# Attention product of a graph layer with its features on the partitions, and a transpose back

### Which function is being tuned?

```python
def _L1_gnn_ref(x, adj, W, a):
    Wh = jnp.einsum('bnf,hfd->bhnd', x, W)              # 4 heads, 64 features each
    ei = jnp.einsum('bhnd,hd->bhn', Wh, a1)
    ej = jnp.einsum('bhnd,hd->bhn', Wh, a2)
    e = ei[:, :, :, None] + ej[:, :, None, :]
    e = jnp.where(e > 0, e, ALPHA * e)
    e = jnp.where(adj[None, None] > 0, e, MASK_VAL)
    att = jax.nn.softmax(e, axis=-1)
    h = jnp.einsum('bhij,bhjd->bhid', att, Wh)          # the attention product
    h = h.transpose(0, 2, 1, 3).reshape(B, N, H * hs)
    return jax.nn.elu(h)

h = jnp.maximum(_layernorm(x, axis=-1), 0.0)
x = x + _L1_gnn_ref(h, adj, L1_gnn_W, L1_gnn_a)
```

### What does the change do?

`v_l1` makes `wh` stationary (64 columns) and `bpt1` moving (128 columns), so that two heads fill the 128 partitions of the bank. `copy_nodes` adds 1 to `wh`; an attention row sums to 1, so the bank holds z + 1. `b_e` takes exp(bank - 1). `elu` writes max(min(exp(z), 1), z + 1), which is elu(z) + 1, into `bE`. A new TensorE step `y_l1` transposes `bE` back into an own bank, and a new VectorE step adds it to `x`. The lists of TensorE, ScalarE, VectorE and GpSimd and both tables are new; they are left out here.

```diff
+                  {"1x": 1, "1f": 1, "1h": 1, "1s": 2, "1p": 2, "1v": 1, "1y": 1, "2x": 1, ...
-                "bE": lambda: [(S["b_full"], at(u, 1, 0))], ...
+                "bE": lambda: [full("1y", u)], ...
...
                     psum = claim("1v", u)
-                    for g in range(G):
-                        for h in range(HEADS):
-                            off = g * F + h * HD
-                            last = nc.tensor.matmul(psum[:, off:off + HD], tile("bpt1", u, g)[:, h * N:(h + 1) * N], cols(tile("wh", u), G)[:, g, h * HD:(h + 1) * HD],
-                                                    start=True, stop=True)
+                    for c in range(FC):
+                        for g in range(G):
+                            for i in range(2):
+                                h = 2 * c + i
+                                last = nc.tensor.matmul(psum[i * HD:(i + 1) * HD, c * T + g * N:c * T + (g + 1) * N], cols(tile("wh", u), G)[:, g, h * HD:(h + 1) * HD],
+                                                        tile("bpt1", u, g)[:, h * N:(h + 1) * N], start=True, stop=True)
                     last.then_inc(J["1v"].full, 1)
+
+                def y_l1(u):
+                    pe.wait_ge(*taken("1v", u))
+                    psum = claim("1y", u)
+                    transposes(psum, [cols(tile("bE", u), FC)[:, c, g * N:(g + 1) * N] for g in range(G) for c in range(FC)]).then_inc(J["1y"].full, 1)
...
                 def copy_nodes(u):
...
-                    nc.scalar.activation(tile("wh", u), bank("1h", u)[:, :], ACT.Copy).then_inc(J["1h"].taken, 1)
+                    if u == 0:
+                        act.wait_ge(ident_ready, 2)
+                    nc.scalar.activation(tile("wh", u), bank("1h", u)[:, :], ACT.Identity, bias=plus1[:, :]).then_inc(J["1h"].taken, 1)
...
                 def b_e(u):
-                    nc.scalar.activation(tile("bE", u), bank("1v", u)[:, :], ACT.Exp).then_inc(S["b_e"], 1)
+                    nc.scalar.activation(tile("bE", u), bank("1v", u)[:, :], ACT.Exp, bias=minus1[:, :]).then_inc(S["b_e"], 1)
...
                 def b_stats(u, l):
-                    dve.wait_ge(*(taken("y0", u) if l == 1 else (S["b_full"], at(u, 1, 0))))
+                    dve.wait_ge(*(taken("y0", u) if l == 1 else taken("1y", u)))
...
                 def elu(u):
 
                     dve.wait_ge(S["b_e"], at(u, 1, 0))
-                    nc.vector.scalar_tensor_tensor(out=flat(x[u]), in0=bank("1v", u)[:, :], scalar=0.0, in1=flat(x[u]),
-                                                   op0=ALU.max, op1=ALU.add).then_inc(J["1v"].taken, 1)
-                    dve.wait_ge(*taken("1v", u))
-                    nc.vector.scalar_tensor_tensor(out=flat(x[u]), in0=tile("bE", u), scalar=1.0, in1=flat(x[u]), op0=ALU.min, op1=ALU.add).then_inc(S["b_full"], 1)
+                    nc.vector.scalar_tensor_tensor(out=tile("bE", u), in0=tile("bE", u), scalar=1.0, in1=bank("1v", u)[:, :], op0=ALU.min, op1=ALU.max) \
+                        .then_inc(J["1v"].taken, 1)
+
+                def y_l1(u):
+                    dve.wait_ge(*full("1y", u))
+                    nc.vector.tensor_tensor(flat(x[u]), bank("1y", u)[:, :], flat(x[u]), ALU.add).then_inc(J["1y"].taken, 1)
```

More of the change, by code:

```diff
@@ L16 @@
 BANK_JOBS = (
[22 rows of a table removed]
[19 rows of a table added]
 )
 PAGE_TILES = (
[53 rows of a table removed]
[54 rows of a table added]
 )
 ROW_PAIRS = (
-    "brow:0:0 brow:2:0 brow:4:0 brow:6:0",
-    "brow:1:0 brow:3:0 brow:5:0 brow:7:0",
+    "brow:1:0 brow:3:0 brow:6:0 brow:7:0",
+    "brow:0:0 brow:2:0 brow:4:0 brow:5:0",
 )
@@ L153, in gnn_stack_kernel @@
                                           ((0, HC), (HC, FC), (HC + FC, FC), (HC + 2 * FC, FC), (HC + 3 * FC, FC * 2 * HEADS)))
-        minus1, minus2, carrier = sb("minus1", [P, 1]), sb("minus2", [P, 1]), sb("carrier", [P, 1])
+        plus1, minus1, minus2, carrier = sb("plus1", [P, 1]), sb("minus1", [P, 1]), sb("minus2", [P, 1]), sb("carrier", [P, 1])
         eps_t, pow_t = sb("eps_t", [P, G]), sb("pow_t", [P, G])
@@ L261, in gnn_stack_kernel @@
         J.update({name: Job("j" + name, n) for name, n in
-                  {"1x": 1, "1f": 1, "1h": 1, "1s": 2, "1p": 2, "1v": 1, "2x": 1, "2q": 1, "2k": 1, "2h": 1, "2s": 2, "2p": 2, "2v": 1, "2y": 1,
+                  {"1x": 1, "1f": 1, "1h": 1, "1s": 2, "1p": 2, "1v": 1, "1y": 1, "2x": 1, "2q": 1, "2k": 1, "2h": 1, "2s": 2, "2p": 2, "2v": 1, "2y": 1,
                    "3x": 1, "3g": 1, "3h": 1, "3s": 1, "3p": 1, "3y": 1}.items()})
@@ L299, in ends @@
                 "bf": lambda: [full("1s", u, 1)], "wh": lambda: [full("1v", u)], "bz1": lambda: [full("1p", u, k)], "bpt1": lambda: [full("1v", u)],
-                "bE": lambda: [(S["b_full"], at(u, 1, 0))], "bin2": lambda: [full("2q", u), full("2k", u), full("2h", u)],
+                "bE": lambda: [full("1y", u)], "bin2": lambda: [full("2q", u), full("2k", u), full("2h", u)],
                 "bq": lambda: [full("2s", u, 1)], "bk": lambda: [full("2s", u, 1)], "vv": lambda: [full("2v", u)],
@@ L715, in _ @@
-                y_c(4); p_c(6); y_c(5); p_c(7); y_c(6); y_c(7)
+                warm(0, 0); warm(0, 1); xt(0); warm(0, 2); m1(0, 0); m1(0, 1); xt(1); m1(1, 0); m1(1, 1); h1(0, 0); h1(0, 1); xt(2); h1(1, 0); s1(0)
+                xt(3); h1(1, 1); m1(2, 0); p(0, 0); xt(4); m1(2, 1); v1(0, 0); s1(1); v1(0, 1); m1(3, 0); m1(3, 1); fold(0, 0); h1(2, 0); m2(0, 0)
+                m2(0, 1); p(1, 0); h1(2, 1); v1(1, 0); h2(0); v1(1, 1); h1(3, 0); s2(0); s1(2); h1(3, 1); xt(5); p(0, 1); m2(1, 0); v2(0); s1(3)
@@ new lines, in _ @@
+                m2(1, 1); xt(6); m1(4, 0); y0(0); p(2, 0); h2(1); v1(2, 0); p(3, 0); v1(2, 1); v1(3, 0); v1(3, 1); bx(0, 1); s2(1); m1(4, 1)
+                nodes(0, 1); f_l1(0); m2(2, 0); p(1, 1); m2(2, 1); v2(1); h1(4, 0); y0(1); s_l1(0, 0); s_l1(0, 1); h1(4, 1); m1(5, 0); h2(2)
+                m1(5, 1); m2(3, 0); bx(1, 1); bp(0, 1, 0); bp(0, 1, 1); m2(3, 1); s2(2); v_l1(0); f_l1(1); h1(5, 0); y_l1(0); xt(7); s1(4); h2(3)
+                s_l1(1, 0); p(2, 1); s_l1(1, 1); m1(6, 0); v2(2); bx(0, 2); p(4, 0); m1(6, 1); v1(4, 0); s2(3); v1(4, 1); qk(0, "2q"); y0(2)
@@ new lines, in _ @@
+                qk(0, "2k"); h1(5, 1); bp(1, 1, 0); s_l2(0); nodes(1, 1); bp(1, 1, 1); s1(5); bx(2, 1); nodes(0, 2); p(3, 1); v_l1(1); m1(7, 0)
+                m1(7, 1); y_l1(1); f_l1(2); v2(3); nodes(2, 1); fold(0, 1); bx(1, 2); y0(3); bp(0, 2, 0); bp(0, 2, 1); m2(4, 0); v_l2(0); m2(4, 1)
+                s_l1(2, 0); s_l1(2, 1); qk(1, "2q"); bx(3, 1); qk(1, "2k"); p(5, 0); y_l2(0); f_l1(3); s_l2(1); v1(5, 0); h2(4); v1(5, 1); h1(6, 0)
+                bp(2, 1, 0); bp(2, 1, 1); s_l1(3, 0); s_l1(3, 1); nodes(1, 2); s2(4); v_l1(2); h1(6, 1); y_l1(2); nodes(3, 1); p(4, 1); h1(7, 0)
@@ new lines, in _ @@
+                bx(2, 2); bp(1, 2, 0); v2(4); x_c(0); qk(2, "2k"); qk(2, "2q"); bp(1, 2, 1); s1(6); y0(4); m2(5, 0); m2(5, 1); s_l2(2); nodes(2, 2)
+                bp(3, 1, 0); bp(3, 1, 1); bx(4, 1); v_l2(1); p(6, 0); h2(5); f_l1(4); v_l1(3); h1(7, 1); s2(5); y_l1(3); bp(2, 2, 0); v1(6, 0)
+                v1(6, 1); g_c(0); s_l1(4, 0); s_l1(4, 1); bx(3, 2); y_l2(1); s1(7); bp(2, 2, 1); s_c(0); qk(3, "2k"); qk(3, "2q"); p(5, 1); v_l2(2)
+                s_l2(3); v2(5); bp(4, 1, 0); nodes(3, 2); nodes(4, 1); bp(4, 1, 1); y0(5); m2(6, 0); v_l1(4); p(7, 0); m2(6, 1); y_l2(2); y_l1(4)
@@ new lines, in _ @@
+                bx(5, 1); v1(7, 0); x_c(1); v1(7, 1); h_c(0); f_l1(5); bx(4, 2); h2(6); bp(3, 2, 0); qk(4, "2k"); qk(4, "2q"); bp(3, 2, 1)
+                s_l1(5, 0); s_l1(5, 1); s2(6); nodes(5, 1); m2(7, 0); s_l2(4); p(6, 1); v_l2(3); v2(6); nodes(4, 2); m2(7, 1); y0(6); g_c(1)
+                y_l2(3); h2(7); bp(5, 1, 0); bx(6, 1); bp(5, 1, 1); x_c(2); bp(4, 2, 0); s_c(1); s2(7); v_l1(5); f_l1(6); h_c(1); y_l1(5)
+                bp(4, 2, 1); nodes(6, 1); s_l1(6, 0); s_l1(6, 1); p(7, 1); v_l2(4); p_c(0); v2(7); bx(5, 2); h_c(2); x_c(3); y_l2(4); g_c(2); y0(7)
@@ new lines, in _ @@
+                qk(5, "2k"); bp(6, 1, 0); bp(6, 1, 1); qk(5, "2q"); v_l1(6); bx(7, 1); nodes(5, 2); y_l1(6); s_c(2); f_l1(7); s_l2(5); g_c(3)
+                bx(6, 2); h_c(3); x_c(4); qk(6, "2q"); s_l1(7, 0); s_l1(7, 1); qk(6, "2k"); nodes(6, 2); bp(5, 2, 0); s_l2(6); s_c(3); y_c(0)
+                bp(5, 2, 1); nodes(7, 1); bp(7, 1, 0); bp(7, 1, 1); v_l2(5); bp(6, 2, 0); v_l1(7); g_c(4); y_l1(7); bp(6, 2, 1); y_l2(5); v_l2(6)
+                s_c(4); bx(7, 2); y_l2(6); qk(7, "2k"); qk(7, "2q"); x_c(5); p_c(1); s_l2(7); nodes(7, 2); h_c(4); g_c(5); bp(7, 2, 0); h_c(5)
@@ L717, in _ @@
+                bp(7, 2, 1); y_c(1); v_l2(7); x_c(6); s_c(5); p_c(2); y_l2(7); h_c(6); g_c(6); y_c(2); x_c(7); p_c(3); p_c(4); s_c(6); p_c(5)
+                g_c(7); y_c(3); s_c(7); y_c(4); h_c(7); p_c(6); y_c(5); p_c(7); y_c(6); y_c(7)
             @block.scalar
@@ L940, in _ @@
```

(103 more changed lines are left out.)

125 lines of the change are left out of this document (31 added, 94 removed), and 150 rows, old and new, of tables (BANK_JOBS, PAGE_TILES, names).

### Where does the old version spend its time?

The page is one execution under the profiler, slowest core; times in us unless marked ns, Lnnn a source line. Parts: engine busy times, 40 slices in busy tenths (PEclk is TensorE's granted clock), DMA queues, the critical chain, the costliest instruction groups (busy, mean ns, idle before and its releaser), DMA issues.

```text
span 323.5 us, 7548 instructions; the slowest of 8 cores (320.4 to 323.5 us)
## 1 busy us (share of the span) xinstructions
PE 313.5 (97%) x2502; PEld 293.6 (91%) x2502; DVE 276.9 (86%) x759; ACT 266.1 (82%) x776; POOL 103.6 (32%) x144
## 2 busy tenths in 40 slices
...
DMA packets 5654, 10.53 MB, mean 33 GB/s; under 512 B 752, under 2 KB 1136, under 8 KB 5616
## 3 DMA queue, kind: packets, MB, share of 16 engines
...
## 4 chain that ended last, share of the span: by engine, by line
PE 69%; DVE 4%; ACT 3%; issue 2%; POOL 1%; DVEq 0%; ACTq 0%
PE bank L408 13%; PE bank L409 13%; PE bank L410 13%; PE bank L419 10%; PE bank L605 4%; PE bank L625 3%; PE bank L526 3%; PE bank L638 2%; PE bank L675 2%; PE bank L688 2%; PE bank L561 2%; PE bank L591 1%; PE bank L505 1%; ACT page L777 1%; PE bank L446 1%
## 5 line engine op out<-in xcount | busy, mean ns | idle before, releaser
L1338 POOL TENSOR_TENSOR page<-page,stat 128x512 f32<-128x512 f32 x30 | 31.7, 1057 | 69.2 <-DVE stat L1165 44.0
L838 ACT ACTIVATE page<-page,stat 128x128 f32<-128x128 f32 x128 | 49.9, 407 | 2.6 <-DVE stat L1160 2.5
L419 PE MATMUL bank<-ident,page 128*128 128x128 f32 x336 | 48.6, 274 | 1.8 <-DVE page L1022 1.6
L419 PEld LDWEIGHTS bank<-ident,page 128*128 128x128 f32 x336 | 38.3, 141 | 5.2 <-DVE page L1022 2.1
L408 PE MATMUL bank<-page_f32r,mlp_w_hi 128*128 128x256 f32 x128 | 38.7, 302 | 1.7 <-DVE page_f32r L1038 1.7
L409 PE MATMUL bank<-page_f32r,mlp_w_hi 128*128 128x256 f32 x128 | 36.5, 285 | 0.0
L410 PE MATMUL bank<-page_f32r,mlp_w_lo 128*128 128x256 f32 x128 | 36.4, 284 | 0.0
L1022 DVE TENSOR_SCALAR page<-x,stat 128x256 f32<-128x256 f32 x64 | 24.6, 428 | 10.0 <-POOL stat L1313 9.9
L1311 POOL TENSOR_TENSOR stat<-stat,eps_t 128x2 f32<-128x2 f32 x32 | 10.0, 314 | 65.4 <-DVE stat L1017 65.4
L1328 POOL TENSOR_TENSOR page<-page,stat 128x256 f32<-128x256 f32 x16 | 10.4, 647 | 59.0 <-DVE stat L1073 59.0
L408 PEld LDWEIGHTS bank<-page_f32r,mlp_w_hi 128*128 128x128 f32 x128 | 24.8, 194 | 2.7 <-DVE page_f32r L1038 2.1
...
## 6 DMA issues: line engine op xcount, KB each, us to landing
...
```

What stands on the lines that cost most here:

```text
L419: last = nc.tensor.transpose(psum[:, i * P:(i + 1) * P], s, ident[:, :])
L838: last = nc.scalar.activation(z[:, h * N:(h + 1) * N], z[:, h * N:(h + 1) * N], ACT.Exp, bias=row_max(u)[:, g * HEADS + h:g * HEADS + h + ...
L1338: nc.gpsimd.tensor_tensor(z, z, spread(row_inv(u)[:, g * HEADS:(g + 1) * HEADS]), ALU.mult).then_inc(S[f"b{l}_norm"], 1)
```

### What were the times without the change?

| what | value |
|---|---|
| time, median of 3 runs | 325.74 us (325.01 to 326.66) |
| profiled execution, slowest core's span | 323.5 us |
| spans of the eight cores | 320.4 to 323.5 us |
| TensorE matmul busy | 313.5 us, 97% |
| TensorE weight load busy | 293.6 us, 91% |
| VectorE busy | 276.9 us, 86% |
| ScalarE busy | 266.1 us, 82% |
| GpSimd busy | 103.6 us, 32% |

### What happened to the run time?

Run time went up by 3.8%.

| | before | after |
|---|---|---|
| time, median | 325.79 us (325.01 to 326.66, 4 runs) | 338.17 us (337.89 to 338.75, 4 runs) |
| ratio | 1 | 1.0383, 95% interval 1.0357 to 1.0408 |
| profiled execution, slowest core's span | 323.5 us | 336.0 us |
| TensorE matmul busy | 313.5 us | 315.3 us |
| span less TensorE busy | 10.0 us | 20.7 us |

The kernel became 12.4 us slower. VectorE's busy time rose by 12.4 us too, although the step of the change, counted by its own instructions, does not add to it. TensorE's busy time rose by 1.8 us and its idle time by 10.7 us.

A forecast was written before the change was run, and what follows sets the result against it. The prediction took the kernel to be bound by TensorE where the change acts. It summed 325.7 - 2.2 = 323.5 us, with 0.71 - 0.44 = 0.27 us saved a unit over eight units, and predicted 323.4 us, range 321.0 to 325.6.

The forecast's parts named there:

- The kernel before is bound by TensorE: Between 200 and 280 us TensorE is busy 80.00 of 80 us; a microsecond less there is about one less overall.
- The product gives back 0.71 us a unit: Second layer's attention product, 16 matmul records a unit: 1.73 us falls to the third layer's 1.02 us.
- four transposes cost 0.44: TensorE turns the elu result back, 0.44 us a unit; net 0.27 us less a unit, 2.2 us over eight units.
- VectorE comes out about even: VectorE's steps of 683 and 765 ns give way to two at 683 ns, some 0.7 us less in all.
- The round trip costs about 1 us a unit and is hidden: x waits for VectorE, TensorE, VectorE, roughly 1 us more a unit, hidden by eight interleaved units except the last.
- The new lists shift the time by a microsecond or two either way: New instruction lists can move the summed 323.5 us by a microsecond or two in either direction.
- The way to the slower side: Unit 7 delay and extra bank job open gaps over 2.2 plus 2 us, ending near 327.5 us; slower by over 0.5%: 0.10.

### Why was the prediction wrong?

**The kernel before is bound by TensorE, and a microsecond less there is one less in the kernel while the order keeps it fed: right, but the condition did not hold.** It was busy 313.5 of 323.5 us before. Afterwards its idle time was 20.7 us in place of 10.0, and its busy time rose by 1.8 us where 2.2 less was forecast.

**The product gives back 0.71 us a unit of two graphs, four transposes cost 0.44: right, with both a little small.** With the lists held fixed and only the step exchanged, the product went from 15.2 to 8.8 us over eight units, 0.80 each, and the transposes added 4.6 us, 0.58 each. The net is 1.8 us less by these two groups (2.8 us by TensorE's whole busy time) where 2.2 was forecast, and in those lists the new step was 1.2% faster than the old one.

**VectorE comes out about even: right for the step, wrong for the engine.** The step's two instructions take 681 and 682 ns against 683 and 765 before. But VectorE's busy time rose from 276.9 to 289.3 us, in instructions that the change leaves alone.

**The round trip costs about 1 us a unit and is hidden: true only in lists made for it.** Put into the old lists at the first slots where the inputs are ready, the step took 334.9 us against 325.1, and VectorE waited 6.9 us ahead of the add from the bank. In the changed kernel that wait is 1.0 us, but from the start of the elu until `x` is whole a unit takes 3.0 us in the mean and not 1.5, so the delay is 1.5 us and not 1.

**The new lists shift the time by a microsecond or two either way: this is the step that failed.** With the old product and elu in the new lists the kernel took 341.9 us, 16.8 more than before. The one or two microseconds rested on no row. The new lists leave the amount of work as it is, but not its duration: what runs beside an instruction is part of its price.

**The way to the slower side had the wrong place and too small a size.** It was sought in the last unit's delay and the extra bank job, as gaps in the last 24 us and in the middle that would end near 327.5 us. The gaps came all along: from 20 to 280 us TensorE is idle 11.2 us, and was idle 0.7 us before. The largest part of its waits, 6.2 us against 1.6, is for VectorE's normalised tile, and not for a bank or the last unit.

The main cause is that in the new order VectorE's SBUF instructions meet GpSimd's and stand until they are over. The normalising instruction of the layer norm went from 428 to 556 ns in the mean with the same median, and VectorE's busy time rose by 12.4 us as the kernel's did. In the changed kernel 14 of its 64 executions are slow, where 4 were; each of the 14 began inside a GpSimd instruction over 256 or 512 columns and ended 0.15 us after it. Two runs show that this costs time. With GpSimd's multiplications and bias adds cut to a quarter, the gap between the old and the new kernel fell from 12.4 to 5.2 us. With all work kept and 23 calls moved so that the two engines meet less, the changed kernel went from 338.2 to 331.2 us, its normalising instruction to 413 ns and VectorE's busy time to 280.3 us. In both, TensorE's wait for the normalised tile fell from 6.2 to 1.6 us. So about 7 of the 12.4 us are shown to hang on it, twice. Each run has a weakness: the first also shortens the path from the row sums to the transposes, the second also lets some of GpSimd's calls run earlier. The Trainium skill states the mechanism in "SBUF — State Buffer", section "SBUF: two separate sides": VectorE and GpSimd share a pair of SBUF ports under an exclusive lock, held for the whole instruction, against VectorE instructions in a 2-port mode, and against those with two SBUF inputs when GpSimd's reads SBUF. The trace agrees in this: the slow instructions read SBUF alone, the normalising ones end 0.15 us after GpSimd's, and those that read a bank are not slow. It differs in one thing: GpSimd's instructions over 2 columns, up to 0.75 us long, did not hold the normalising ones that began inside them (406 to 411 ns, 6 times), so not every GpSimd instruction holds VectorE to its end. Which mode an instruction ran in no row shows.

What is open is the rest, 5.7 us between the reordered kernel and the one before. In the profiles it is 1.6 us more TensorE busy time and 4.1 us more idle time. VectorE's busy time is still 3.4 us above before in it, 2.0 us of this in the dot products with 256 columns, of which four are still slow; it is 5.0 us above its baseline in the shortened pair. That this is the whole rest was not tried. The other candidate is the room for the round trip. In the reordered kernel VectorE waits 0.2 us ahead of the adds, so the trip itself is hidden, but `x` is whole only 3.0 us after the elu began, where it took 1.5. The run with the old step in the new lists kept that delay, and no run here has the new order without that delay.
